# Interleaving word taking with bias additions, writing the first lists in eights, scattering the first records one unit later, and reordering the loads on SyncE in a sparse graph attention kernel

## The edit

The word steps of tile 1 are done one for each half group from group 11 on, between bias additions, and four more ahead of the copy of the gate's weights; the packs of tile 1 come after groups 4, 6, 9 and 10 instead of 9 to 12. The list of tile 1 is written after each round of eight, and each gather of tile 1 waits for its own eight. The scatters of windows 0 and 1 go before units 3 and 8 (before: 2 and 7), that of window 2 before unit 16 (before: 15). The turning and projecting of the next tile's rows on TensorE, and their copies on ScalarE, are done in the last unit of a tile instead of its first. SyncE loads the dense tile's rows ahead of a unit's records.

```diff
-FIRST_PACK = 9
+FIRST_PACKS = [4, 6, 9, 10]
+FIRST_WORDS = 11
 def scatter_plan():
-    at = {2: 0}
+    at = {UNIT_OF[2, 0] - 1: 0}
     for k, w in KEYS_AT.items():
-        last = UNIT_OF[WINDOWS[w][0] - 1, 0] - (w > 1)
+        last = UNIT_OF[WINDOWS[w][0], 0] - 1
...
             for k in range(len(UNITS)):
+                if k - 1 in PIECE_AT and PIECE_AT[k - 1][1] is None:
+                    load_dense_rows(PIECE_AT[k - 1][0])
                 for p in LOAD_AT.get(k, []):
                     load_record(p)
                 if k + 2 in PIECE_AT and PIECE_AT[k + 2][1] is None:
                     load_dense_x(PIECE_AT[k + 2][0])
-                if k - 1 in PIECE_AT and PIECE_AT[k - 1][1] is None:
-                    load_dense_rows(PIECE_AT[k - 1][0])
...
-                if p == 1:
-                    pool.wait_ge(first_listed, c + 1)
                 for s in range(SIZES[k]):
...
+                    if p == 1 and (first_slot(1, c) + s) % 8 == 0:
+                        pool.wait_ge(first_listed, (first_slot(1, c) + s) // 8 + 1)
...
                 project_kv(g)
-                k = g - FIRST_PACK
-                if 0 <= k < PARTS:
-                    pack_part(1, k)
+                if g in FIRST_PACKS:
+                    pack_part(1, FIRST_PACKS.index(g))
...
-                if c == 0 and p + 1 < T:
+                ends = c == n_chunks(p) - 1 and p + 1 < T
+                if ends:
                     turn_rows(p + 1)
...
-                if c == 0 and p + 1 < T:
+                if ends:
                     project_qr(p + 1)
...
-                if c == 0 and p + 1 < T:
+                ends = c == n_chunks(p) - 1 and p + 1 < T
+                if ends:
                     copy_xs(p + 1)
...
-                if c == 0 and p + 1 < T:
+                if ends:
                     copy_r(p + 1)
...
-            def take_words(t):
+            def take_words(t, begin=0, end=2 * N):
...
+                for step in range(begin, min(end, 2 * list_rounds(t) - 1)):
...
             def sort_rows(t):
...
-                    if t == 1 and done < n_chunks(1) and first_slot(1, done + 1) <= 8 * k + 8:
-                        write_rows(rec_in_u[:, 1], got, first_slot(1, done), first_slot(1, done + 1)).then_inc(first_listed, 1)
-                        done += 1
+                    if t == 1:
+                        write_rows(rec_in_u[:, 1], got, 8 * k, 8 * k + 8).then_inc(first_listed, 1)
...
                 for half in range(2):
                     b = 2 * g + half
+                    if g >= FIRST_WORDS:
+                        dve.drain()
+                        take_words(1, b - 2 * FIRST_WORDS, b - 2 * FIRST_WORDS + 1)
                     dve.wait_ge(kv_summed, b + 1)
...
-            take_words(1)
+            dve.drain()
+            half_way = 2 * (GROUPS - FIRST_WORDS) + 4
+            take_words(1, 2 * (GROUPS - FIRST_WORDS), half_way)
             dve.wait_ge(gate_spread, 1)
             nc.vector.tensor_copy(gate_w[:], ps_x[:, 0:2 * D]).then_inc(gate_ready, 1)
+            take_words(1, half_way)
```

More of the change, by code:

```diff
@@ L1165, in take_words @@
                 got = wtop[:, first:first + 8 * list_rounds(t)]
[L1166 to L1174, removed]
+                for step in range(begin, min(end, 2 * list_rounds(t) - 1)):
+                    k = (step + 1) // 2
+                    if step == 0:
+                        dve.wait_ge(part_packed, part_no(t, PARTS - 1) + 1)
+                        nc.vector.max(got[:, 0:8], w[:])
+                    elif step % 2:
+                        last = nc.vector.match_replace(words[:], got[:, 8 * k - 8:8 * k], w[:] if k == 1 else words[:], USED)
+                        if k == 1:
+                            last.then_inc(words_taken, 1)
+                    else:
+                        nc.vector.max(got[:, 8 * k:8 * k + 8], words[:])
                     dve.drain()
@@ L1213, in sort_rows @@
             def sort_rows(t):
-                rounds, j, done = list_rounds(t), BATCH_OF[t].index(t), 0
+                rounds, j = list_rounds(t), BATCH_OF[t].index(t)
                 n = 8 * rounds
```

## The program it belongs to

```python
attn = einsum('nhc,mhc->hnm', x @ Wq + bq, x @ Wk + bk) / sqrt(32)
neg = where(adj == 0, -inf, attn)
e = where(adj == 0, 0, exp(neg - max(neg, -1)))
out = einsum('hnm,mhc->nhc', e / sum(e, -1), x @ Wv + bv)
x_r = x @ Ws + bs
beta = sigmoid(concat([out, x_r, out - x_r]) @ Wb)
y = layernorm(x + beta * x_r + (1 - beta) * out)
```

## Where the time went without the edit

| | |
|---|---|
| median of 3 runs | 1698.73 us |
| profiled execution, its time / its span | 1692.9 us / 1691.1 us |
| mean granted TensorE clock | 0.747 |
| VectorE busy | 1317.6 us (78%) |
| GpSimd busy | 1203.5 us (71%) |
| TensorE / ScalarE busy | 1037.8 us (61%) / 834.6 us (49%) |
| gathers on GpSimd, L743 | 1057 in all: 1053.9 us busy, 319.3 us of gaps named "issue" |
| GpSimd busy in each 100 us from 700 to 1600 | 76.3 to 76.9 us |

### One profiled run, no edit

The page is one execution under the profiler, slowest core; times in us unless marked ns, Lnnn a source line. Parts: engine busy times, 40 slices in busy tenths (PEclk is TensorE's granted clock), DMA queues, the critical chain, the costliest instruction groups (busy, mean ns, idle before and its releaser), DMA issues.

```text
span 1691.1 us, 19935 instructions
## 1 busy us (share of the span) xinstructions
PE 1037.8 (61%) x4648; PEld 641.3 (38%) x4708; DVE 1317.6 (78%) x3330; ACT 834.6 (49%) x1581; POOL 1203.5 (71%) x1745
## 2 busy tenths in 40 slices
PE   7405555577564365676767766776777784454564
PEld 5202323354342233343434443443454342243353
DVE  4887888889876388877867777886886888887585
ACT  2305434346645145654565657674866685331222
POOL 5265774777667776677777777777777777777774
PEclk9656767778786678777877787777787787766575
DMA  9758976769786477787699878988799798333431
GB/s 357 288 213 319 278 264 225 261 223 331 261 316 236 172 249 281 275 322 254 246 334 326 299 266 317 350 301 324 296 352 331 284 340 302 107 95 111 108 101 53
DMA packets 129220, 438.45 MB, mean 259 GB/s; under 512 B 25319, under 2 KB 60606, under 8 KB 96334
## 3 DMA queue, kind: packets, MB, share of 16 engines
q1 hardware_dynamic: 74718, 297.15, 47.4%
q0 software_dynamic: 53808, 135.83, 25.3%
q10 hardware_dynamic: 576, 4.19, 0.6%
HBM read 417.69 MB, written 19.44 MB: 258 GB/s over the span
## 4 chain that ended last, share of the span: by engine, by line
DVE 29%; POOL 28%; issue 16%; DVEq 9%; PE 7%; DMA 6%; ACT 3%; SPq 0%; ACTq 0%; POOLq 0%
POOL s_kv L743 24%; DVE s_raw L1136 4%; DVE s_kv L1134 4%; DVE s_wtop L1174 3%; DMA s_d_in<-in_adj 3%; DVEq L1173 3%; DVE s_kv L1156 2%; POOL node_records L715 2%; DVE s_top L1218 2%; DVEq L1323 2%; PE s_acc L923 2%; POOL out_rows L723 2%; PE s_ps_w L773 1%; DVEq L1225 1%; DVE s_d_max L1334 1%
## 5 line engine op out<-in xcount | busy, mean ns | idle before, releaser
L743 POOL DMA_INDIRECT s_kv<-kv_rows,s_rec_in x1057 | 1053.9, 997 | 396.4 <-issue 319.3
L773 PE MATMUL s_ps_w<-s_mask,s_bit_w 128*128 128x512 bf16 x1001 | 330.6, 474 | 276.6 <-ACT s_mask L945 273.7
L945 ACT ACTIVATE s_mask<-s_adj_in 128x2048 bf16<-128x2048 f32 x252 | 477.9, 1898 | 30.4 <-PE s_ps_w L773 15.8
L923 PE MATMUL s_acc<-s_kv,ident 128*128 128x128 f32 x2114 | 326.8, 326 | 122.8 <-DVE s_kv L1156 122.6
L923 PEld LDWEIGHTS s_acc<-s_kv,ident 128*128 128x128 f32 x2114 | 318.0, 241 | 147.4 <-DVE s_kv L1156 145.1
L773 PEld LDWEIGHTS s_ps_w<-s_mask,s_bit_w 128*128 128x128 bf16 x1008 | 102.6, 112 | 470.4 <-ACT s_mask L945 349.8
L1134 DVE TENSOR_TENSOR s_kv<-s_kv,s_ps_q 128x1792 f32<-128x1792 f32 (+17 forms) x76 | 152.7, 2009 | 74.9 <-DMA s_kv<-kv_rows,s_rec_in 73.1
L978 ACT ACTIVATE s_ps_q<-s_sc 128x56 f32<-128x56 f32 (+17 forms) x76 | 16.9, 222 | 347.9 <-DVE s_sc L1147 347.9
L1136 DVE TENSOR_REDUCE s_raw<-s_kv 128x56 f32<-128x1792 f32 (+17 forms) x76 | 152.6, 2007 | 5.6
L1156 DVE TENSOR_TENSOR s_kv<-s_kv,s_ps_q 128x1792 f32<-128x1792 f32 (+17 forms) x76 | 152.2, 2003 | 5.7 <-ACT s_ps_q L978 3.7
L1174 DVE MAX8 s_wtop<-s_words 128x8 f32<-128x512 f32 x171 | 118.8, 695 | 14.8 <-issue 1.3
(11 more groups left out here) (258 smaller groups left out, 1469.1 us busy)
## 6 DMA issues: line engine op xcount, KB each, us to landing
s_adj_in<-in_adj SPq DMA_DIRECT2D x248, 1024.0 KB, 8.1
s_kv<-kv_rows,s_rec_in POOLq DMA_INDIRECT x1057, 5.6
kv_rows<-s_kv SPq DMA_DIRECT2D x16, 512.0 KB, 7.6
s_rec_in<-node_records SPq DMA_DIRECT2D x62, 106.0 KB, 6.7
s_kv<-in_x_cols SPq DMA_DIRECT2D x4, 1024.0 KB, 8.5
s_adj_in<-in_adj ACTq DMA_DIRECT2D x4, 1024.0 KB, 15.8
s_d_in<-in_x_cols SPq DMA_DIRECT2D x8, 512.0 KB, 8.9
s_d_v<-kv_rows SPq DMA_DIRECT2D x8, 512.0 KB, 10.2
```

The source lines that it names most:

```text
L743: nc.gpsimd.indirect_dma_start(out=kv[0:n, START[k] + s], out_offset=None, in_=kv_dram[:, :], in_offset=bass.IndirectOffsetOnAxis(ap=rec_i ...
L773: last = nc.tensor.matmul(w[:], bit_w[:, slab], mask[:, k % 2, s * WORD:(s + 1) * WORD], start=False, stop=(slab == SLABS - 1))
L923: last = nc.tensor.matmul(acc[:, c * D:(c + 1) * D], ident[:], kv[:, START[k] + s, D:2 * D], start=(s == 0), stop=(s == SIZES[k] - 1))
L945: nc.scalar.activation(mask[:, q % 2], adj_in[:, q % ADJ_RING], ACT.Sign, accum_out=edges[:, t, h:h + 1]).then_inc(masked, 1)
```

## Timing with the edit

New time over old: 0.9836, so faster.

The changed kernel takes 1672.65 us (median of 4 runs, 1669.86 to 1674.81), the kernel before 1698.33 us (4 runs, 1695.23 to 1701.44). The medians are 25.7 us apart (0.9849 of the time before); the ratio estimated from all the runs is 0.9836, 95% interval 0.9817 to 0.9855. Work is unchanged: VectorE 1317.5 us, GpSimd 1206.1 us, ScalarE 834.6 us busy.

The account below looks back on a forecast made before the run. GpSimd, gathering back to back from 700 us on, was taken to set the end. Terms 7 + 12 + 17 = 36 us, less 2 for waits that come back, gave a median of 1665 us, range 1650 to 1684.

Parts of the forecast that it names:

- GpSimd's early waits set the end: GpSimd gathers back to back from 700 us; the end moves by earlier waits given up: 35.0 us scatters, 31.8 us ring slots.
- SyncE's order: Dense rows ahead of the record load at 577.59 us: VectorE's 22.56 us stall and 17 us of GpSimd ring waits go.
- The start: Word steps fill VectorE's 4.4 us idle between last bias additions: first gather about 6 us sooner, VectorE's chain about 4.
- Windows 0 and 1: Scatter waits mostly turn into ring waits; VectorE gains 4 us, 1 before tile 2, 2.2 in unit 0: 7 in all.
- late records: Later scatters bring records after GpSimd needs them: two or three 10 us starvations, about 1710 us; chance of slower 0.05.
- The projection in a tile's last unit: In unit 0 ScalarE's exponential sat behind the copy of tile 2's rows until 151.21 us; VectorE gains 2.2 us there.
- Window 2: Its scatter waits 12.15 us for spots; with unit 15's 13 gathers (17 us) put ahead, that wait goes: 12 us.

## Looking back

### Why the forecast of the gain was right, and which step of it missed

The forecast was a gain of 34 us, to 1665 us with a range of 1650 to 1684; measured were 25.7 us, 1672.65 us, inside the range. The main cause of the gain is the order of two loads on SyncE, worth 15 us; the step that failed is the gain at windows 0 and 1. Point by point:

**GpSimd's early waits set the end: held.** From about 700 us on GpSimd gathers back to back, one slot in about 1.30 us, and the lead that a unit has there (20.3 us at tile 13) is nearly the lead at the last (18.7 us at tile 63).

**SyncE's order, forecast at 17 us: held, and it is the main cause.** SyncE runs its program in order. A load of a record that waited for an output store until 577.59 us stood ahead of the dense tile's adjacency rows; VectorE waited 22.56 us for these, and GpSimd then waited 17.2 us for ring slots. With the dense rows ahead they went out at 538.59 us, and both waits were gone. That edit alone takes the kernel before from 1699.27 to 1683.86 us; taking it out of the changed kernel brings 1672.65 to 1687.74 us. So it is worth about 15 us of the 26, where 17 were forecast. The Trainium skill says in "Trainium Architecture — The Big Picture", section "Inside one NeuronCore", that each engine has an instruction stream of its own and meets the others only at semaphores; the trace agrees, as a wait at the head of SyncE's stream held up a load that depended on nothing in it.

**The start, forecast at 6 us for the first gather and 4 for VectorE: about a third smaller.** The first gather came 4.4 us sooner. The forecast took all the 4.4 us of VectorE's idle time between the last bias additions as filled; the first MAX8 of the list sort moved only from 67.46 to 65.11 us, 2.35 us. The list in eights gave the other 2.07 us. With the start alone changed the kernel was 5.2 us faster (interval 2.2 to 7.5 us).

**Windows 0 and 1, forecast at 7 us in all, start included: missed, and this is the step that failed.** The forecast saw that the spot waits would turn into ring waits, and so they did (12.03 us at 154 us, 11.72 us at 271 us). What it left out is that the record loads go with the scatter in SyncE's program too. The records of tiles 4 to 7 went out at 334.67 us instead of 305.90 us, behind four adjacency loads that wait for ScalarE, although the scatter was over before 304.8 us. GpSimd, done with tile 3 at 328.7 us, waited 13.53 us for the first of them, and tile 4 started 3.3 us later than in the profile of the kernel before, instead of 7 us sooner. The forecast did name late records, but as the unlikely way to a slower kernel, and not as a term of its sum. With the record loads alone moved one unit up on SyncE the wait was gone and the kernel took 1662.92 us, 9.7 us less (8 us by the ratios). That is 36.4 us below the kernel before, where the forecast's terms sum to 36 us. So close an agreement is in part luck: SyncE's order gave 15 us instead of 17, the start 5.2 instead of 4, and the scatters and the projection together 16 instead of 15 (3 beside the start, and 12), each known to a few us only.

The projection in a tile's last unit did what was forecast of it in unit 0, as far as profiles tell: at unit 3 the lead was 4.6 us with the start alone and 8.1 us with the start and the projection (and the earlier scatters). How much of this lead went on is open, since VectorE then waited for the first dense rows. Before, in the changed kernel, and in the kernel before with only SyncE's order changed:

```profile
221.15 0.75 DVE L1343 TENSOR_SCALAR s_d_pen<-s_d_in 128x1024 bf16<-128x1024 f32 x1 [0.19 <-DMA s_d_in<-in_adj]
...
223.43 0.69 DVE L1346 TENSOR_SCALAR s_d_pen<-s_d_in 128x1024 bf16<-128x1024 f32 x1 [7.84 <-DMA s_d_in<-in_adj]
...
228.73 0.95 DVE L1343 TENSOR_SCALAR s_d_pen<-s_d_in 128x1024 bf16<-128x1024 f32 x1 [7.11 <-DMA s_d_in<-in_adj]
```

The third kernel does the same work as the first up to there, and yet its rows came 7.6 us later. Against it tile 4 of the changed kernel starts 4.2 us sooner, against the first 3.3 us later; so of the 7 us forecast at least 3 and at most 10 are missing. Whether the change itself made VectorE wait longer for these rows is not shown.

In the changed kernel SyncE issued them at 198.50 us (195.84 before), and they landed 25 us later in either kernel. The Trainium skill, "DMA: Bandwidth & Descriptors", section "Queues, rings and completion order", says that each DMA engine consumes the descriptors of one ring in order; by that rule a late load would stand behind the 12 adjacency loads of 1 MB that SyncE had issued from 151.63 us on. The trace agrees as far as it goes: the DMA engines were 98% busy from 150 to 200 us, and the median landing of the eight loads of dense rows of this size is 12.2 us (11.4 before).

**Window 2, forecast at 12 us: right for its wait, and a third of it given back.** The 12.15 us wait for spots went to nothing: tile 7 started 8.3 us sooner than before, where tile 4 had started 3.3 us later, a step of 11.6 us. Then the same fault as above, record loads behind adjacency loads, cost 4.20 us ahead of tile 8. With the record loads sooner that wait went too. All that the change does beside SyncE's order and the start is worth 6.3 us as it stands (1694.03 with the start alone, 1687.74 with everything but the order), and 16 us with the record loads put right (6.3 + 9.7). Putting the three scatters and their record loads back made the kernel 7 to 11 us slower, which leaves nothing, within a few us, for the place of the projection; it was not changed by itself.

In sum: of 36 us in the terms, 8 to 10 were lost because the new scatter positions dragged the record loads behind adjacency loads, and the 15 us of the order on SyncE are the largest part of what came.

### What to carry to other kernels

A transfer is as late as the slowest wait ahead of it in its issuing engine's program, so for every load that is waited for, look at what its queue did just before it issued, and put loads that have all they need ahead of loads that may block. When a step is moved on one engine, look for what is keyed to the same position on others: here one plan placed the scatter on GpSimd and the loads on SyncE, and moving both gave back 8 to 10 us of the gain. And where two kernels run the same instructions in the same order on the engine that sets the end, a ledger of their starts shows in which unit a microsecond is won and in which it is lost; totals of waits don't.

### What was not expected

- The ring and the spots stand in for one another. At 271 us the changed kernel paid 11.72 us for a ring slot; before, it had been 7.50 us and then 12.12 us for spots. After the fix of the record loads, 6.98 us came back at 397 us. With VectorE busy for 88.6 us of the 100 from 300 to 400 us in that kernel (88.7 in the changed one), GpSimd can't get further ahead than 60 slots allow.
- Profiled spans understate the gain: 18.1 us against 25.7 us in the medians. The profiled execution of the kernel before took 1692.9 us, 5.4 us below its median, that of the changed kernel 1674.81 us, 2.2 us above its own. In the former the first dense rows came just in time (0.19 us of waiting). With only SyncE's order changed, which touches nothing ahead of that point, VectorE waited 7.11 us for them, and every unit from 7 to 18 was 7.5 us later than in the profile of before. So this wait varies between executions of one and the same work; that the median run of the kernel before has it is likely, but no second profile of that kernel was taken.
- Gathers got faster while DMA was still loaded: 1.00 us each at 235 us, 0.89 us at 260 us, in both kernels, where the later slots of tile 2 take fewer rows.
